# Reordering the matrix groups of a chunk and spreading the outputs' bias over three chunks

**Profile.** The page is one execution under the profiler, slowest core; times in us unless marked ns, Lnnn a source line. Parts: engine busy times, 40 slices in busy tenths (PEclk is TensorE's granted clock), DMA queues, the critical chain, the costliest instruction groups (busy, mean ns, idle before and its releaser), DMA issues. The chain is left out here.

```text
span 3187.4 us, 127292 instructions
## 1 busy us (share of the span) xinstructions
PE 2188.0 (69%) x49112; PEld 1615.4 (51%) x49112; DVE 2727.1 (86%) x10562; ACT 1358.3 (43%) x4849; POOL 1101.6 (35%) x1329
## 2 busy tenths in 40 slices
PE   1000000477777679999999999999999999556689
PEld 0000000344444457776667776677676777423379
DVE  6999999799999868888888888888888888699966
ACT  5101100255555445555555555555555555344455
POOL 0000000178888733333333333333333333234300
PEclk8555555799999955555555555555555555576789
DMA  4000000133333322222222222222222222232212
GB/s 167 0 0 0 0 0 0 70 129 135 135 135 135 142 45 46 46 46 45 47 44 46 46 46 46 44 46 46 45 46 46 44 46 45 71 115 92 69 65 104
DMA packets 379976, 197.15 MB, mean 62 GB/s; under 512 B 260016, under 2 KB 349368, under 8 KB 378296
## 3 DMA queue, kind: packets, MB, share of 16 engines
q1 hardware_dynamic: 378216, 189.41, 21.3%
q10 hardware_dynamic: 1232, 0.39, 0.1%
HBM read 98.14 MB, written 91.52 MB: 60 GB/s over the span
## 5 line engine op out<-in xcount | busy, mean ns | idle before, releaser
L1045 POOL TENSOR_TENSOR scan_lhs<-scan_raw_sb,scan_pair_mask 128x128 f32<-128x128 f32 x392 | 170.4, 456 | 1006.9 <-ACT scan_raw_sb L1084 1006.9
L1107 ACT ACTIVATE scan_sc_root<-scan_st 128x1 f32<-128x1 f32 x784 | 159.0, 203 | 615.1 <-DVE scan_st L1311 610.8
L1185 PE MATMUL scan_z_ps<-scan_grad,scan_lhs_scaled 32*32 32x32 f32 x6264 | 301.8, 246 | 115.9 <-DVE scan_grad L1328 92.9
L1037 POOL TENSOR_SCALAR scan_kq_blocks<-scan_kq_compact,constants 128x256 f32<-128x256 f32 x392 | 359.4, 932 | 9.2 <-DMA scan_kq_compact<-dram_kq_features 9.2
L764 PE MATMUL ps_qk<-constants,proj_w_nat 128*128 128x128 f32 x8 | 2.2, 434 | 499.8 <-DMA proj_b_row<-in_ttt_b_dram 499.8
L1191 PE MATMUL scan_w_ps<-scan_grad,scan_lhs_scaled 32*64 32x32 f32 x6264 | 341.8, 300 | 0.0
L1117 ACT ACTIVATE scan_lhs_scaled<-scan_lhs,scan_sc_rq 128x128 f32<-128x128 f32 x784 | 315.1, 402 | 23.8 <-DVE scan_sc_rq L1316 14.2
L460 DVE SCALAR_TENSOR_TENSOR pool<-pool,limits 128x12768 f32<-128x12768 f32 (+2 forms) x24 | 322.1, 13422 | 2.4 <-POOL pool L398 1.6
L1185 PEld LDWEIGHTS scan_z_ps<-scan_grad,scan_lhs_scaled 32*32 32x32 f32 x6264 | 190.9, 140 | 248.9 <-DVE scan_grad L1328 237.5
L1309 DVE CUSTOM_DVE_ANT_0 scan_sc_y<-scan_z_ps,scan_g_lr 128x32 f32<-128x32 f32 x784 | 150.3, 192 | 169.5 <-PE scan_z_ps L1185 149.6
L1191 PEld LDWEIGHTS scan_w_ps<-scan_grad,scan_lhs_scaled 32*64 32x64 f32 x6264 | 237.2, 199 | 50.1
(11 more groups left out here) (294 smaller groups left out, 5707.7 us busy)
## 6 DMA issues: line engine op xcount, KB each, us to landing
dram_scan_rows<-proj_row SPq DMA_DIRECT2D x98, 272.0 KB, 2.1
scan_rows<-dram_scan_rows SPq DMA_DIRECT2D x784, 34.0 KB, 2.1
dram_kq_features<-proj_kqT SPq DMA_DIRECT2D x98, 256.0 KB, 2.1
scan_kq_compact<-dram_kq_features SPq DMA_DIRECT2D x196, 128.0 KB, 2.4
image<-in_x_dram SPq DMA_DIRECT2D x8, 1568.0 KB, 19.9
dram_q_tokens<-proj_qk_rotated SPq DMA_DIRECT2D x98, 128.0 KB, 1.7
dram_scan_outputs<-scan_zbar SPq DMA_DIRECT2D x784, 16.0 KB, 1.6
fin_z<-dram_scan_outputs SPq DMA_DIRECT2D x14, 896.0 KB, 5.1
```

The lines of the kernel that those rows point to most:

```text
L1037: nc.gpsimd.tensor_scalar(kqE[:, p, :, :, j // 2, j % 2, :], kqc[:, j // 2, :, p * CH:(p + 1) * CH, :], k.chan_head[:, j % 2:j % 2 + 1], N ...
L1185: last = nc.tensor.matmul(out[rows_of(r)], pairs[rows_of(r)], grads[rows_of(r)], start=False, stop=True)
```

**Old kernel.**

| | before |
|---|---|
| median of 3 runs | 3191.93 us (3188.84 to 3193.99) |
| profiled execution, time | 3189.16 us |
| profiled execution, span | 3187.4 us |
| DVE busy over the span | 2727.1 us (86%) |
| PE busy over the span | 2188.0 us (69%) |
| PE, DVE, ACT busy in 1200 to 2400 us (scan alone) | 1115.70, 999.89, 609.34 us |
| granted PE clock there | 0.50 of full speed |
| chunks in 1200 to 2400 us | 580, so 2.07 us each |

**Reference program.**

```python
def step(carry, inp):
    W1c, b1c = carry
    xq, xk, xv, et = inp
    Z1 = xk @ W1c + b1c
    grad = _ln_l2_bwd(Z1, xv - xk, g, bb)
    Attn1 = jnp.tril(xq @ xk.swapaxes(-1, -2))
    b1_bar = b1c - jnp.tril(et) @ grad
    Z1_bar = xq @ W1c - et * Attn1 @ grad + b1_bar
    last_eta = et[..., -1, :, None]
    W1n = W1c - (last_eta * xk).swapaxes(-1, -2) @ grad
    b1n = b1c - (last_eta * grad).sum(-2, keepdims=True)
    return ((W1n, b1n), xq + _ln(Z1_bar, g, bb, EPS_IN))
```

**Change tried.** The order of PE's groups in a chunk becomes: z of the next chunk, pairs, state update, bias for z, outputs' bias, queries, products, keys. The outputs' bias of a half tile is given out over the first three chunks of the next half: row group 0, row group 1, then row groups 2 and 3, in the middle of the chunk. For that the sums of the gradients get a ring of 16 chunks in place of 8, the first write of an output bank moves from the queries to the pairs, and ACT copies the outputs and the key rows one chunk later. The number of matmuls does not change.

```diff
@@ -898,6 +898,7 @@
 
 
 HALF = CH // 2
+OUTPUT_BIAS = ((0,), (1,), (2, 3), ())
 PAIRS = HEADS // 2
 PW = 2 * CS
 KQ_LOADS = (3, 2)
@@ -940,7 +941,7 @@
         g2 = sb("g2", [P, HD])
         wini, wmean = sb("w_init", [P, 2, HD]), sb("w_mean", [P, 3])
         wsb = sb("w_state", [P, 2, 2, HD])
-        gsum = sb("grad_sum", [P, CH, HD])
+        gsum = sb("grad_sum", [P, 2 * CH, HD])
         gmean = sb("grad_sum_mean", [P, HD])
         rows = sb("rows", [P, 2, CH, ROW])
         kq_rows = sb("kq_compact", [P, 3 * PAST])
@@ -1118,12 +1119,12 @@
                         nc.scalar.activation(rate_s[:], last_rate[:], ACT.Copy, scale=rq[:]).then_inc(rate_ready, 1)
                         if n == 0:
                             raw_out(T, 1)
-                        if n == 2 and T > 0:
+                        if n == 3 and T > 0:
                             zbar_out(T - 1, 1 - p, 1)
-                        if n == 6:
+                        if n == 7:
                             zbar_out(T, p, 0)
-                        if n in (3, 4) and T < TILES - 1:
-                            key_rows(T + 1, 1 - p, n - 3)
+                        if n in (4, 5) and T < TILES - 1:
+                            key_rows(T + 1, 1 - p, n - 4)
                         if n == 6 and T < TILES - 1:
                             raw_out(T + 1, 0)
 
@@ -1153,18 +1154,14 @@
 
                 def add_b(out, w):
                     for r in range(PAIRS):
-                        nc.tensor.matmul(out[rows_of(r)], k.pair_ones[rows_of(r)], gsum[rows_of(r), w, :], start=True, stop=False)
-
-                def add_b_to_outputs(r, half, n=HALF, first=0):
-                    at = half * HALF + first
-                    return nc.tensor.matmul(zb_ps[half][rows_of(r), first * HD:(first + n) * HD], k.pair_ones[rows_of(r)],
-                                            gsum[rows_of(r), at:at + n, :].rearrange("p n d -> p (n d)"),
+                        nc.tensor.matmul(out[rows_of(r)], k.pair_ones[rows_of(r)], gsum[rows_of(r), w % (2 * CH), :], start=True, stop=False)
+
+                def add_b_to_outputs(r, p, half):
+                    at = p * CH + half * HALF
+                    last = nc.tensor.matmul(zb_ps[half][rows_of(r), 0:HALF * HD], k.pair_ones[rows_of(r)],
+                                            gsum[rows_of(r), at:at + HALF, :].rearrange("p n d -> p (n d)"),
                                             start=False, stop=True, skip_group_check=True)
-
-                def end_half(half, part):
-                    for r in (0, 1) if part == 0 else (2, 3):
-                        last = add_b_to_outputs(r, half)
-                    if part == 1:
+                    if r == PAIRS - 1:
                         last.then_inc(zbar_done, 1)
 
                 def keys_base(out, p, n, w, whole=False):
@@ -1178,7 +1175,7 @@
                     for r in range(PAIRS):
                         half = slice(64 * (r % 2), 64 * (r % 2) + 64)
                         nc.tensor.matmul(zbar(n)[rows_of(r)], kqE[half, p, r // 2, n, 1].rearrange("p h t -> p (h t)"),
-                                         wsb[half, w, r // 2, :], start=(n % HALF == 0), stop=False, skip_group_check=True)
+                                         wsb[half, w, r // 2, :], start=False, stop=False, skip_group_check=True)
 
                 def through_z(out, pairs, grads):
                     for r in range(PAIRS):
@@ -1196,7 +1193,7 @@
                 def through_zbar(p, n):
                     for r in range(PAIRS):
                         last = nc.tensor.matmul(zbar(n)[rows_of(r)], lhs_s[rows_of(r), n % 2, PW:2 * PW], grad[rows_of(r), n % 2, :],
-                                                start=False, stop=False, skip_group_check=True)
+                                                start=(n % HALF == 0), stop=False, skip_group_check=True)
                     last.then_inc(zbar_added, 1)
 
                 def zbar(n):
@@ -1230,23 +1227,28 @@
                     for n in range(CH):
                         c = T * CH + n
                         end = c == TILES * CH - 1
+                        pe.wait_ge(grad_ready, c + 1)
+                        pe.wait_ge(lhs_ready, c + 1)
                         if not end:
-                            pe.wait_ge(grad_ready, c + 1)
-                            pe.wait_ge(lhs_ready, c + 1)
                             through_z(z_of(n + 1), lhs_s[:, n % 2, 0:PW], grad[:, n % 2, :]).then_inc(z_ready, 1)
+                        if n % HALF == 0 and T > 0:
+                            pe.wait_ge(zb_ready, 2 * T if n else 2 * T - 1)
+                        through_zbar(p, n)
+                        if not end:
                             state_update(p, n).then_inc(w_updated, 1)
-                        if n % HALF == 0 and (T > 0 or n > 0):
-                            pe.wait_ge(zb_ready, 2 * T if n else 2 * T - 1) if 2 * T > 0 else None
-                        else:
-                            pe.wait_ge(grad_ready, c + 1)
-                            pe.wait_ge(lhs_ready, c + 1)
+                        if c < TILES * CH - 2:
+                            pe.wait_ge(sum_ready, c + 1)
+                            add_b(z_of(n), p * CH + n + 1)
+                        if T > 0 or n >= HALF:
+                            for r in OUTPUT_BIAS[n % HALF]:
+                                add_b_to_outputs(r, p if n >= HALF else 1 - p, 1 - n // HALF)
+                        products_here = n >= HALF and T < TILES - 1
+                        if products_here and n == CH - 1 and p == 1:
+                            mean_sum()
+                        if end:
                             pe.wait_ge(w_copied, c + 1)
                         queries_base(p, n, n % 2)
-                        through_zbar(p, n)
-                        if c < TILES * CH - 2:
-                            pe.wait_ge(sum_ready, c + 1)
-                            add_b(z_of(n), (n + 1) % CH)
-                        if n >= HALF and T < TILES - 1:
+                        if products_here:
                             first = 2 * (n - HALF)
                             if n == HALF:
                                 pe.wait_ge(kqE_ready, 4 * (T + 2))
@@ -1256,20 +1258,15 @@
                                 pe.wait_ge(kq_loaded[p], kq_in(T + 2))
                             products(T + 1, 1 - p, first)
                             last = products(T + 1, 1 - p, first + 1)
-                            if n == CH - 1 and p == 1:
-                                pe.wait_ge(sum_ready, c + 1)
-                                last = mean_sum()
                             if n % 2 == 1:
                                 last.then_inc(raw_done, 1)
                         if c < TILES * CH - 2:
                             pe.wait_ge(w_copied, c + 2)
                             keys_base(z_of(n), *here(n + 2), (n + 1) % 2)
-                        if n % HALF < 2 and not (T == 0 and n < HALF):
-                            end_half(1 - n // HALF, n % HALF)
 
                 over_tiles(tile)
-                for part in range(2):
-                    end_half(1, part)
+                for r in range(PAIRS):
+                    add_b_to_outputs(r, 1, 1)
 
             @block.vector
             def _(dve):
@@ -1333,8 +1330,8 @@
                             even = n == 0 and p == 0 and T > 0
                             if even:
                                 dve.wait_ge(mean_ready, T // 2)
-                            nc.vector.scalar_tensor_tensor(out=gsum[:, (n + 1) % CH, :], in0=grad[:, n % 2, :],
-                                                           scalar=rate_s[:], in1=gmean[:] if even else gsum[:, n, :],
+                            nc.vector.scalar_tensor_tensor(out=gsum[:, (p * CH + n + 1) % (2 * CH), :], in0=grad[:, n % 2, :],
+                                                           scalar=rate_s[:], in1=gmean[:] if even else gsum[:, p * CH + n, :],
                                                            op0=ALU.mult, op1=ALU.add).then_inc(sum_ready, 1)
 
                 over_tiles(tile)
```

**Outcome.** The kernel now needs 1.8% less time.

| | before | after |
|---|---|---|
| median | 3191.3 us (4 runs) | 3132.46 us (4 runs, 3130.47 to 3134.57) |
| ratio | | 0.9815, 95% interval 0.980 to 0.983 |
| profiled execution, time and span | 3189.16 and 3187.4 us | 3130.91 and 3129.1 us |

A forecast was written before the change was run, and what follows sets the result against it. The scan's loop through DVE and PE was taken to set the time; of 0.5 us a tile held behind two chunks (49 us over 98 tiles), about 36 us would be won, giving 3156 us, range 3140 to 3190 us.

The forecast's parts named there:

- DVE and the loop set the time, PE matters where its queue holds the next z: Scan: z, seven DVE operations, gradient, next z set the time; PE matters only behind chunks 4 and 5 of every tile.
- The bias behind chunks 4 and 5 holds the next z 0.25 us each: Gradient sum's start to next z: 0.67 us behind chunk 4's bias, 0.42 without; 0.5 us a tile, 49 us in all.
- In the middle of the chunk a row group catches up, and one or two row groups a chunk are cheap: Chunks with products, no bias: 0.24 us of idle weight loader should take the issue of two or four extra passes.
- The way to the slower side that I named, three held chunks: One-row-group bias holds PE's queue 0.42 us; three chunks lose 0.2 us each, 10 us more, 3202 us; slower had chance 0.11.
- 0.35 to 0.4 us a tile are won there, 36 us: Behind chunks 4 and 5: of the 0.5 us a tile held by outputs' bias, 0.35 to 0.4 won, about 36 us.
- Nothing to win in the first half of a tile: Behind chunk 0, with bias and no products, the weight loader was already idle 0.54 us when the gradient came: no gain.
- The update one group later costs nothing: The later update delays ACT's copy and scaling, which seem to have room before the gradient; nothing charged.

**Why the time fell by 59 us, and not by 36.**

The main cause is the order of PE's groups, by way of the shapes of their tiles (of the array; a token tile is eight chunks, and its chunks 4 to 7 carry the products of the next). A chunk's groups come in three shapes: z of the next chunk, the gradient's part of the outputs ("pairs") and both biases 32 x 32, the state update 32 x 64, queries, products and keys 64 x 32. The old order changed shape five times a chunk, the new one four times, and a change costs about 0.13 us at the granted clock of 0.50. In the chunks that have products and bias, where PE is the last to be ready, that took a chunk from 2.14 to 1.99 us (0.02 us of it because the keys follow the products 0.21 in place of 0.23 us later). The run that shows it: the kernel after with the queries moved ahead of the bias for z, which only brings the fifth change back, took 3184.8 us, 52 us more than the kernel after. The Trainium skill says in "TensorEngine Tiling (Array Packing)", section "Key Properties", that changing the tiling mode drains TensorE; the starts here agree in so far as a change costs time, with 0.24 to 0.26 us behind a change against 0.13 us without.

The runs also price the diff's other two parts, in the old order. The mean of the gradient sums, moved alone in the kernel before, took 24 us off; the outputs' bias, moved and spread alone, put 19 us on. Minus 24, plus 19 and minus 52 us make minus 57, where minus 59 us was measured, and the run with the fifth change back, which has the first two parts, stood at minus 6 us where they make minus 5. The parts do not simply add. In the new order the spreading cost at most 2 or 3 us (3132.5 against 3129.9 us with the bias at its old place), and the order was worth 52 us with the spreading and about 37 us without it, 61 less the 24 us of the mean sum. The order alone was not run, so that last figure is an estimate.

The forecast, step by step:

- *DVE and the loop set the time, PE matters where its queue holds the next z.* Right. It was too narrow in one thing: what DVE itself took was held for fixed.
- *The bias behind chunks 4 and 5 holds the next z 0.25 us each.* The size was right (0.25 and 0.20 us in the mean), the reason was half of it. The bias passes that the forecast read as starting at 2006.10 were the second half of it; the first two started at 2005.89. Those chunks were full because of the bias (0.41 us of PE's time) and because of five changes of shape. Chunk 6, with five changes and no bias, held nothing; with four changes and the bias still there, 0.08 us of hold was left in each.
- *In the middle of the chunk a row group catches up, and one or two row groups a chunk are cheap.* This step failed, and with it the mechanism of the forecast. With the bias alone moved and spread, in the old order, the kernel took 3208.0 us, 19 us more than before. A bias in one row group puts the next group of PE off by 0.53 to 0.54 us, one in two row groups by 0.55 us, and at either place two of them add 0.41 to 0.42 us to PE's chunk. In the old order spreading it over three chunks therefore pays it three times. With the new order but the bias back at the end of two chunks the kernel took 3129.9 us, no slower than the change itself. The way to the slower side that I named, three held chunks, is what the bias did by itself; the new order, which the forecast gave no price, paid for it. That the forecast had the right sign is luck.
- *0.35 to 0.4 us a tile are won there, 36 us.* The gaps from the gradient to the next z lost 0.30 us in chunks 5 and 6 and gained 0.06 us in chunk 7: 23 us.
- *Nothing to win in the first half of a tile.* This step failed too, and it is the one that took the time below the range: chunks 0 to 3 lost 0.35 us a tile, some 35 us. The idle weight loader behind chunk 0 showed only that PE did not hold the next z. Two other things were missed. The diff moves the mean of the gradient sums ahead of chunk 7's products, and DVE waited for it 0.50 us in every second tile, 0.22 us after; with that move alone in the kernel before, the time fell by 24 us. The shapes have a part in this as well: the mean's 32 x 32 matmuls started 0.37 us behind the 64 x 32 products, and start 0.13 us behind the bias for z. And POOL's batch stretches DVE's operations where the two meet: one with two tensors in SBUF that runs into one of POOL's two-tensor operations ends 0.05 us behind POOL's end. With POOL's scan work cut to next to nothing the kernel before took 3124.2 us (65 us less) and the kernel after 3091.6 us. Only 33 us are left between these two, so 26 us of the 59 us are fewer and shorter meetings. About 12 us of these came with the mean sum's move, which brought ACT's copy and POOL's start ahead by 0.16 us in even tiles.
- *The update one group later costs nothing.* Nothing of it shows: with POOL's work cut, the time from z to the end of the gradient is 1.45 to 1.46 us in every chunk after the change.

The sum, by the places in the tile: 23 us in the gaps of chunks 5 to 7, 10 us in that of chunk 0, 25 us in the operations from z to the gradient, 2 us in the gap of chunk 1: 60 us, measured 59 us. The meetings are shown to be the cause of DVE's longer operations; which of them a given shift hits was read after the fact and not forecast.

On the meetings the Trainium skill, "SBUF — State Buffer", section "SBUF: two separate sides", says that a VectorE operation with two SBUF inputs and a GpSimd operation that reads SBUF take a shared port pair as an exclusive lock, for the whole instruction. For POOL's TENSOR_TENSOR the traces agree (DVE ends 0.05 us behind it), and only DVE operations with two SBUF inputs were stretched. For its TENSOR_SCALAR of 0.92 us they do not: a DVE operation that ran into one ended 0.51 us behind its start, 0.41 us ahead of its end. The measurement decides.

**What to carry to other kernels.**

Where PE runs many small matmuls in several tile shapes, write the shape beside each group and count the changes in the loop; neighbours of one shape are nearly free to swap and worth putting together. Look at every statement that a diff moves, for the wait that it feeds, also the one that runs in every second tile. Where DVE and POOL both work in a tight loop, take the time of one DVE operation with and without POOL beside it ahead of calling the chain fixed: a shift of POOL's start by 0.16 us in every second tile went with 12 us here. And price every part of a diff by itself: here two of three parts won, and the spreading of the bias alone lost 19 us.

**What the runs showed of the hardware that I had not expected.**

- A group of eight 32-column passes costs PE 0.13 us behind one of the same tile shape and 0.24 to 0.26 us behind another shape, at the granted clock of 0.50.
- A 32 x 128 bias matmul puts off the next group by 0.53 to 0.54 us in one row group and 0.55 us in two. Spread over three chunks in place of two, in the old order, it cost 19 us more.
- A DVE operation of 0.17 us took 0.72 us because a POOL operation of 0.62 us ran beside it; such meetings were worth 65 us of 3189 us. Only DVE operations with two tensors in SBUF were stretched, 324 in 1200 us; those that read z from PSUM never were.
